# A three-layer MLP streamed in groups of two K tiles instead of three

### What does this kernel compute?

```python
# r_x: (512, 12288), zeros and ones; W1: (256, 12288); W2: (32, 256); Wout: (1, 32)
h1 = jax.nn.relu(jnp.dot(x, W1.T) + b1)
h2 = jax.nn.relu(jnp.dot(h1, W2.T) + b2)
out = jnp.dot(h2, Wout.T) + bout
```

### Which lines change?

T goes from 3 to 2. There are then 48 groups in 12 turns of the ring instead of 32 in 8. A transfer brings 6144 bytes per partition (768 KB) in place of 9216 (1152 KB); x is rounded in two pieces of one tile each; the conversions, subtraction and sum of ScalarE and VectorE act on 512 or 1024 columns where they had 768 and 1536. The four slots of `raw` and of the rounded tensors shrink by a third. The order of the matmuls within a group, and all code, stay as they are.

```diff
 P = 128
 NB = 512
-T = 3
+T = 2
 RING = 4
 WARM_UPS = 8
```

### Where does the old version spend its time?

How to read it: one execution, slowest core, us unless ns; L and a number is a source line. 1 busy time by engine, 2 the same in 40 slices (tenths; PEclk the granted TensorE clock), 3 DMA queues, 4 the chain that set the end, 5 groups by cost and what they waited for, 6 DMA issues and landing times.

```text
span 101.3 us, 1432 instructions
## 1 busy us (share of the span) xinstructions
PE 96.6 (95%) x414; PEld 73.2 (72%) x414; DVE 63.0 (62%) x102; ACT 76.4 (75%) x100; POOL 0.2 (0%) x4
## 2 busy tenths in 40 slices
PE   5979999999999999999999999999999999999971
PEld 2346888888877877777777778777777777787830
DVE  1055777666666667776666666677766666669131
ACT  5308987888788889888788878898788878889430
POOL 0000000000000000000000000000000000000000
PEclk9999999999999999999999999999999999999999
DMA  2999999999999999999999999999999999992000
GB/s 38 399 431 433 422 429 429 418 426 422 433 411 429 426 422 411 437 429 411 426 426 429 407 433 422 426 411 437 429 411 429 426 426 407 433 397 84 0 0 7
DMA packets 5193, 37.81 MB, mean 373 GB/s; under 512 B 708, under 2 KB 712, under 8 KB 1352
## 3 DMA queue, kind: packets, MB, share of 16 engines
q1 hardware_dynamic: 5192, 37.79, 89.8%
HBM read 37.79 MB, written 0.00 MB: 373 GB/s over the span
## 4 chain that ended last, share of the span: by engine, by line
PE 91%; DMA 3%; DVE 3%; ACT 1%; issue 0%
PE h_ps L179 90%; DMA raw<-xw 3%; DVE w_lo L240 1%; ACT w_hi L297 1%; DVE h L270 1%; PE h_ps L192 0%; PE y_ps L199 0%; DVE h L275 0%; DVE x_r L235 0%; DVE y L279 0%
## 5 line engine op out<-in xcount | busy, mean ns | idle before, releaser
L179 PE MATMUL h_ps<-x_r,w_lo 128*128 128x512 f32 x192 | 77.3, 402 | 0.7 <-DVE x_r L235 0.7
L179 PE MATMUL h_ps<-x_r,w_hi 128*128 128x512 f32 x192 | 76.0, 396 | 0.0
L235 DVE CAST x_r<-raw 128x512 fp32r<-128x512 f32 x64 | 33.0, 557 | 27.5 <-DMA raw<-xw 27.5
L301 ACT ACTIVATE low_copy<-raw 128x1536 bf16<-128x1536 uint16 x32 | 46.9, 1467 | 0.0
L179 PEld LDWEIGHTS h_ps<-x_r,w_lo 128*128 128x128 f32 x192 | 36.6, 191 | 13.7 <-DVE x_r L235 6.4
L179 PEld LDWEIGHTS h_ps<-x_r,w_hi 128*128 128x128 f32 x192 | 36.8, 192 | 7.0
L297 ACT ACTIVATE w_hi<-raw 128x768 fp32r<-128x768 f32 x32 | 27.2, 849 | 18.5 <-DMA raw<-xw 18.5
L240 DVE TENSOR_TENSOR w_lo<-raw,w_hi 128x768 fp32r<-128x768 f32 x32 | 30.6, 955 | 4.1 <-ACT w_hi L297 4.1
L301 ACT ACTIVATION_READ_ACCUMULATOR low_copy<-raw (+1 forms) x32 | 6.0, 187 | 0.0
L169 PE MATMUL h_ps<-zeros 128*128 128x512 bf16 x8 | 3.6, 634 | 0.0
L169 PEld LDWEIGHTS h_ps<-zeros 128*128 128x128 bf16 x8 | 1.2, 151 | 2.2 <-issue 2.2
(11 more groups left out here) (11 smaller groups left out, 1.5 us busy)
## 6 DMA issues: line engine op xcount, KB each, us to landing
raw<-xw SPq DMA_DIRECT2D x30, 1152.0 KB, 8.6
raw<-xw SPq DMA_DIRECT2D x1, 896.0 KB, 5.7
raw<-xw SPq DMA_DIRECT2D x2, 256.0 KB, 5.0
raw<-xw SPq DMA_DIRECT2D x1, 512.0 KB, 7.4
raw<-xw SPq DMA_DIRECT2D x1, 384.0 KB, 3.3
held<-consts SPq DMA_DIRECT2D x1, 36.0 KB, 7.1
out<-y SPq DMA_DIRECT2D x1, 2.0 KB
```

Of the source, the lines that this page charges most:

```text
L179: last = nc.tensor.matmul(h1_ps[:, m, :], half(w, s, t, m), x_r[:, s, t * NB:(t + 1) * NB], start=False, stop=False, skip_group_check=True)
L235: nc.vector.tensor_copy(x_r[:, slot_of(s, 1), t * NB:(t + n) * NB], raw_x(s, t, n)).then_inc(x_pieces_rounded, 1)
L301: nc.scalar.activation(low_copy[:, s, :], low, ACT.Copy, accum_out=low_sums[:, bass.ds(r * RING + (s - 1), 1)]).then_inc(x_checked, 1)
```

### What were the times without the change?

| what | us |
|---|---|
| median of 3 runs | 102.74 (102.72 to 104.95) |
| profiled execution, time | 103.18 |
| its span | 101.3 |
| TensorE busy | 96.6 |
| ScalarE busy | 76.4 |
| VectorE busy | 63.0 |

### What was predicted before the run?

The prediction took DMA to set the pace, with TensorE about 0.05 us per group behind. From 102.74 us it took 1.2 saved at the end and added 0.8 for openings, about 102.3; it predicted 102.2 us, between 100.8 and 104.4.

### What happened to the run time?

New time over old: 1.088, so slower.

The kernel became slower. Its median is 112.04 us (111.16 to 113.58, 4 runs) beside 103.84 us for the kernel before (102.72 to 104.97, 4 runs). The ratio is 1.088, with a 95% interval from 1.074 to 1.101. The profiled execution took 112.32 us, with a span of 110.4 us where it was 101.3. Some executions run in a slower state, and while medians and ranges count all runs, ratios and their intervals leave those out.

A forecast was written before the change was run, and what follows sets the result against it.

The forecast's parts named there:

- the steady part: Middle of the kernel, paced by slot landings: about 89 us either way, as long as the DMA rate holds.
- three other loads: Ring of slots: a slot is reloaded with three other loads ahead of it, 5.6 us.
- the opening: Start of the kernel: smaller ScalarE conversion and subtraction may start TensorE some 0.6 us earlier; counted as nothing.
- the net 1.2 us at the end: End of the kernel: 1.8 us less matmul work, less 0.6 us for the last full slot landing later.
- ScalarE's fixed costs: ScalarE's group rises above 1.91 us, steady part 2.7 us longer, about 105 us; slower by over 2% had 0.16 overall.
- the first rival: DMA: 6144-byte rows move 3% slower than 9216-byte rows, about 105 us; slower by over 2% had 0.16 overall.
- the prediction's own sum: Whole kernel: 102.74 - 1.2 + 0.8, about 102.3 us.
- The work behind the last full slot: End of the kernel, TensorE: 16 matmuls left, 3.6 us, instead of 24, 5.5 us.
- Sixteen more groups: Whole kernel: sixteen more transfers and group openings, if 0.05 us each, add 0.8 us.

### Why was the prediction wrong?

It said 102.2 us and no real change; the kernel took 112.04 us, 8.8% more than before.

**The main cause: too few bytes on order.** The ring kept four slots while each shrank by a third. Just after a request the kernel has three loads of 768 KB on order, 2304 KB, instead of 3456 KB. At that depth single rows stall and DMA engines run out of work, and the DMA delivers 377 to 385 GB/s in the middle of the kernel instead of 422 to 425. With two tiles and six slots (3840 KB on order) it took 104.24 us, 1.1% above the kernel before instead of 8.8%, rows and transfers unchanged. With the old three tiles, four slots and rows of 9216 bytes, but each slot asked for one group later (2304 KB on order), it took at least 108.0 us, 5.1% above, and 204 of 3613 rows were slow where none had been. Two tiles and six slots, each asked for two groups later (2304 KB again), took 109.19 us, 6.4% above.

**The step that failed.** The prediction said that the steady part stays the same as long as the DMA rate holds, and for the rate it gave only that three other loads, 5.6 us of work, lie ahead of each reload. The count itself was one too high: at full pace a load landed 5.49 us after its issue, and that is two loads ahead of it (3.7 us) and the load itself. It also took a queue that is rarely empty for one that is deep enough. In fact the slots landed every 2.04 us on average instead of 1.86. Over 46 intervals that is 46 x (2.040 - 1.857) = 8.4 us, of the 9.1 us between the two profiled executions. Most slots still came about 1.85 us apart. Seven of the 46 intervals, 2.48 to 2.99 us long, make 6.1 of the 8.4 us. The ring turns such lateness into lost time: the next request for a slot waits until the slot has landed and been read, so nothing else fills the gap.

**A term put at nothing: the opening.** The prediction expected TensorE to start perhaps 0.6 us earlier, and counted nothing for the opening. The first full slot now needs 1024 KB to have landed instead of 1536 KB, which is 1.2 us less at 425 GB/s. Yet VectorE took it at 8.04 us instead of 7.43. Between 4 and 8 us the DMA moved 294 GB/s where it had moved 429. That is 1.8 us later than the bytes alone would have it; with the 8.4 us, and less the net 1.2 us at the end, it comes to 9.0 of the 9.1 us. With six slots that slot came at 6.39 us, with six slots and late requests at 7.97, and what decides it stays open.

**The rivals that it named.** It gave two ways to about 105 us: rows of 6144 bytes move 3% slower, or ScalarE's fixed costs make it the bound. Neither explains the loss. The usual row moved at 26.3 bytes per ns (6144 bytes in 234 ns) and before at 26.2 (9216 in 352 ns). With six slots, at full rate, the usual row of 6144 bytes took 238 ns, 1.4% longer than two thirds of 352: something like the first rival is there, at half its size. ScalarE needed 50.59 to 52.27 us, 1.68 us, for a group (forecast 1.54 to 1.8) and was idle for 21.2 us waiting for the DMA. The true way was not among them. The 102.2 us forecast is also 0.1 below the prediction's own sum, which gives 102.3.

**What held.** The work behind the last full slot became shorter by what was forecast: from VectorE's start on the last full slot to the end of the big matmuls it took 6.05 us before (91.00 to 97.05) and 4.26 after (101.89 to 106.15, each end being the start of the last matmul plus one pitch of 0.23), 1.8 us less, since 16 matmuls are left in place of 24:

```profile
101.89 0.76 DVE L235 CAST x_r<-raw 128x512 fp32r<-128x512 f32 x2 [0.93 <-DMA raw<-xw]
...
102.37 0.50 PE L179 MATMUL h_ps<-x_r,w_lo 128*128 128x512 f32 x1 [0.18 <-DVE x_r L235]
...
105.92 0.39 PE L179 MATMUL h_ps<-x_r,w_hi 128*128 128x512 f32 x1
```

**A term of the right kind, too small.** Sixteen more groups were put at 0.05 us each, 0.8 us. With six slots, where nothing stalls, 768 KB land every 1.88 us and 1152 KB every 2.78. Two thirds of 2.78 is 1.85, so a transfer has a fixed part, estimated from these two: 1.88 = a + b and 2.78 = 1.5 a + b give a = 1.80 and b = 0.08 us. Each slot fetched as two transfers gave 2.86 us in place of 2.78, 0.08 again. Sixteen transfers then cost 1.3 us. That is as much as the 1.2 us that the prediction counted as saved at the end, and with the stalls gone the small groups are still not faster than the large ones (1.011). The fixed part shows in the rows themselves: 238 ns for 6144 bytes and 352 for 9216 leave 10 ns per row, and eight rows per engine are 0.08 us. Every transfer here has 128 rows, so no run tells a cost of the transfer from one of its rows.

**What the size of the transfer explains.** The Trainium skill, page DMA: Bandwidth & Descriptors, section Rules for kernel authors, advises at least 1 MiB per DMA for the highest bandwidth. The change went from 1152 KB to 768 KB, across that line. The trace agrees in direction, with 418 GB/s at 768 KB beside 425 at 1152 KB when enough is on order, but that is 1.6% and not the 8.8%. The kernel with 1152 KB transfers and 2304 KB on order lost at least 5.1%, without crossing the line.

**What stays open.** Shortage makes slow rows, but the trace doesn't show what holds the slow row itself: whether an engine that has run dry resumes slowly, or whether late rows come in any case and a deep queue keeps their wait out of the record. Where between 2304 and 3456 KB the limit lies, and whether bytes or time count, wasn't tried. The number of transfers on order is not what counts: it was three before and three after the change.

### What carries over to other kernels?

When a ring's slots shrink, count what is on order just after a request, in bytes and microseconds, and keep it by adding slots. Here 3456 KB (8.3 us of work) streamed at 422 to 425 GB/s (412 to 413 in twice as many transfers), and 2304 KB (5.5 us) at 377 to 414, by kernel and window. A DMA share of 0.97 to 1.0 in the windows does not show that the DMA is at its rate: look at the GB/s and at the spacing of landings, since slow rows count as busy. The changed kernel had such shares at 377 to 385 GB/s. A wait moved in the old kernel, which changes only the moment of the request, separates depth from size at no other cost.

### What did the runs show that was not expected?

After the start, slow rows appear and vanish with the depth of the queue alone. At the start, where every kernel's queue has just been filled, all of them show some, and no run tells why: of the 128 rows of 3072 bytes in the first load of the three-tile kernel, 23 are slow, up to 991 ns where 121 is usual. With 3456 KB or more on order they are gone by 12 us save for three; with 2304 KB they go on to the end.

The Trainium skill, page DMA: Bandwidth & Descriptors, section Anatomy of one DMA, puts a fixed 2.0 us beside the time of the bytes for a transfer issued from GpSimd, most of it the wait for the write's receipt. The first transfer here, 384 KB issued from SyncE, landed 3.34 us after its issue, and 384 KB are 0.93 us at 425 GB/s, so 2.4 us are left over. Twenty-three of its 128 rows are the late ones just named. Behind other loads little of it is left: a transfer more costs 0.08 us.

TensorE ran at half speed for a stretch of the opening. In the changed kernel it had waited 2.01 us for VectorE up to 8.53 us, and then the granted clock was at the 1.2 GHz level:

```profile
8.00:10.00 2.00, 1.47 (x4) 0.96 (x4) 1.23 (x3) 1.78 (x4) 0.00 (x0) 0.69 1.02 424
10.00:12.00 2.00, 2.00 (x5) 1.34 (x5) 1.51 (x4) 1.82 (x4) 0.00 (x0) 0.50 0.79 323
```

```profile
10.97 0.63 PE L179 MATMUL h_ps<-x_r,w_hi 128*128 128x512 f32 x1
11.40 0.63 PE L179 MATMUL h_ps<-x_r,w_lo 128*128 128x512 f32 x1
```

Matmuls started 0.43 us apart there, and 0.23 from 12.22 us on. The kernel before has the same spacing early, although its page shows the clock at 1.0 from the beginning:

```profile
7.35 0.63 PE L179 MATMUL h_ps<-x_r,w_lo 128*128 128x512 f32 x1
7.78 0.63 PE L179 MATMUL h_ps<-x_r,w_hi 128*128 128x512 f32 x1
```

There it lasts from 6.92 us to 10.46. So the kernel before did not run at full clock throughout either, and the two do not differ in this. The length of the wait alone does not decide it: the kernel before had waited 0.69 us when its slow stretch began, and with two tiles and rows 9216 bytes apart TensorE waited 1.63 us up to 8.39 us and went on 0.23 us apart. Nor is it the cause of the loss. The three-tile kernel with the later requests has no such stretch, its matmuls 0.23 us apart from 8.04 to 9.43 us, and took 108.12 us. In the changed kernel ScalarE, which would pass a late TensorE on to the ring, waited 22.1 us before its conversions of the weights, 21.2 of them for the DMA.
